# Two more comparisons in the rounding of an 8-bit quantiser, in a fused retention and BitLinear layer

## The chip, the cores and the metric

One Trainium2 chip, all 8 NeuronCores. Each core works on one of the eight batch rows; no core talks to another. The metric is the device time of the slowest core, in microseconds (us). Names of the engines: TensorE (PE in the profile; its weight loads are PEld), VectorE (DVE), ScalarE (ACT), GpSimd (POOL) and SyncE (SP), which issues DMAs.

## The reference

The layer is `x = x + layernorm(attn(layernorm(x)))`, then `x = x + layernorm(ffn(layernorm(x)))`, for x of shape 8 x 4096 x 1024 in float32. The attention half is a chunked linear attention with decay and plays no part in the change. The feed-forward half is:

```python
def act_quant(x):
    scale = 127.0 / jnp.clip(jnp.max(jnp.abs(x), axis=-1, keepdims=True), 1e-05)
    return jnp.clip(jnp.round(x * scale), -128, 127) / scale
def bit_linear(x, w):                      # weights are rounded to -1, 0, 1
    ...
    return jnp.einsum('bsd,hd->bsh', xq, wq)
h = bit_linear(x, w1)                      # 1024 -> 4096
h = depthwise_conv1d(h.transpose(0, 2, 1), conv_w, conv_b)
h = h.transpose(0, 2, 1)
h = jax.nn.silu(h)
return bit_linear(h, w2)                   # 4096 -> 1024
```

## The kernel before, in words

The program has three stages, each a block of its own, one after the other. The first is attention over 32 blocks of 128 tokens. The second rounds the weights w1 and w2 and transposes them. The third is the feed-forward half over 16 windows of 256 tokens, and it begins near 6390 us of the span. The change is in the third stage alone.

The third stage has two functions. `emit_mm1(n)` loads window n (line 901), normalises each of its two halves of 128 tokens, and quantises the half in four pieces of 256 columns. For each piece VectorE multiplies by the scale into `UU` (line 962), casts to the integer `II` (965), forms `DD5 = UU + 0.5 - II` (967), compares that with a threshold into `G1` (971), adds a second comparison into `UU` (974), adds up `UU - 1 + II` (977), and writes the scaled result into `XQTM` (981). TensorE then transposes the half (993), ScalarE copies it into `XQFM` (998), and after both halves TensorE multiplies with w1: 32 hidden chunks of 8 matmuls, 128x256 each (1016), each chunk copied out by ScalarE (1023).

`emit_tail(n)` takes the hidden rows of window n through the convolution and SiLU (1041 to 1057), finds the largest magnitude of each token (1061 to 1109), and broadcasts the scale into `SBCS` (1134). Then comes a loop over 32 hidden chunks, called "the loop" below. For each chunk VectorE runs six instructions on 128x256: the multiply into `UU` (1146), the cast (1149), `DD5` (1151), `G1` (1154), `UU` (1157), and the sum into `HQ` (1160). TensorE then runs four matmuls 128x512 on that chunk (1179). `HQ` has two halves, so VectorE may begin chunk c once the matmuls of chunk c-2 are done, and TensorE may begin chunk c once `HQ` of chunk c is written. After the loop VectorE takes the sums out of PSUM (`FFO`, 1199), normalises, adds the residual (1234), and the result is stored; the load of a later window waits for that store.

The order is written out by hand: `emit_mm1(0)`, and then for each n from 1 to 15 `emit_mm1(n)`, a copy of the edge columns (1258, waits for all of the first products of window n), and `emit_tail(n-1)`; at the end `emit_tail(15)`. Every engine works in that order. A helper (line 64) puts a drain before any instruction that reads or writes what an earlier one on the same engine wrote, so each of the six steps of a chunk waits for the one ahead of it.

Of the kernel before, what the change touches and what calls it, by code (L numbers as in the profile page):

```python
# [12 lines left out]
ALU = mybir.AluOpType  # L13
# [153 lines left out]
def build_program(T=4096):  # L167
# [55 lines left out]
    for n in ["T", "V", "S", "P", "SP", "SPd", "Pd", "xd0", "xd1", "td",  # L223
# [33 lines left out]
    p = Plan(nc, sems)  # L257
# [10 lines left out]
         reads=("xt",), writes=("DKVEB",), wait=[call])  # L268
    p.op("V", lambda v: v.tensor_copy(MASKB[:], ctab[:, 0:256]),
         reads=("ctab",), writes=("MASKB",))  # L270
    p.op("V", lambda v: v.tensor_copy(DQ2B[:, 0:1024], xt[:, 1024:2048]),
         reads=("xt",), writes=("DQ2B",))
    p.op("V", lambda v: v.tensor_copy(DQ2B[:, 1024:2048], x1t[:, 0:1024]),
         reads=("x1t",), writes=("DQ2B",))
    cast4 = p.op("V", lambda v: v.tensor_copy(GCTB[:], Sst[0:64, 0:2048]),
                 reads=("Sst",), writes=("GCTB",), inc=True)
# [13 lines left out]
    for c in range(16):  # L290
# [3 lines left out]
            reads=("WBIG", "GNCOL"), writes=("WBIG",),  # L294
# [12 lines left out]
    for b in range(NB):  # L307
# [18 lines left out]
             reads=("xt",), writes=("bn6",), wait=[x_ms])  # L326
        p.op("V", lambda v, xb=xb: v.bn_stats(bn6[:, 6:12], xb[:, 512:1024]),
             reads=("xt",), writes=("bn6",))
        p.op("V", lambda v: v.bn_aggr(bn2[:], bn6[:]),
             reads=("bn6",), writes=("bn2",))  # L330
        ve = p.op("V", lambda v, so=so: v.tensor_scalar(
            stats[:, so:so + 1], bn2[:, 1:2], EPS, None, op0=ALU.add),
            reads=("bn2",), writes=("stats",), inc=True)
        pw = p.op("P", lambda g, so=so: g.tensor_tensor(
            stats[:, so + 1:so + 2], stats[:, so:so + 1], NEGH[:, 0:1],
            op=ALU.pow), wait=[ve], inc=True)
# [3 lines left out]
            reads=("bn2", "stats"), writes=("stats",), wait=[pw], inc=True)  # L340
# [3 lines left out]
            reads=("xt", "stats"), writes=("ln1",), wait=[bc], inc=True)  # L344
# [5 lines left out]
        for c in range(8):  # L350
# [3 lines left out]
                reads=("ln1", "IDENT"), writes=("PT",),  # L354
# [3 lines left out]
                        reads=("PT",), writes=("ln1",), wait=[tms],  # L358
# [90 lines left out]
        if b > 0:  # L449
            sg_v = p.op("V", lambda v: v.tensor_mul(Sst[:], Sst[:], GCTB[:]),  # L450
                        reads=("Sst", "GCTB"), writes=("Sst",),
# [3 lines left out]
                         reads=("Sst",), writes=("Sbb",), wait=[sg_v],  # L455
# [5 lines left out]
        for wv_i, (src, dst, nm_s, nm_d, h0, rms_) in enumerate([  # L461
# [8 lines left out]
            for hh in range(8):  # L470
# [5 lines left out]
                           reads=(nm_s, "IDENT"), writes=("PT",),  # L476
# [417 lines left out]
    def emit_mm1(n):  # L894
# [12 lines left out]
        for jj in range(2):  # L907
            so = 32 * pb + 16 * jj
            xb = X1[:, jj * 1024:(jj + 1) * 1024]
            p.op("V", lambda v, xb=xb: v.bn_stats(bn6[:, 0:6],  # L910
                                                  xb[:, 0:512]),
                 reads=("X1T",), writes=("bn6",), wait=[x_ms])
            p.op("V", lambda v, xb=xb: v.bn_stats(bn6[:, 6:12],
                                                  xb[:, 512:1024]),
                 reads=("X1T",), writes=("bn6",))
            p.op("V", lambda v: v.bn_aggr(bn2[:], bn6[:]),
                 reads=("bn6",), writes=("bn2",))
            ve = p.op("V", lambda v, so=so: v.tensor_scalar(
                stats[:, so:so + 1], bn2[:, 1:2], EPS, None, op0=ALU.add),
                reads=("bn2",), writes=("stats",), inc=True)  # L920
            pw = p.op("P", lambda g, so=so: g.tensor_tensor(
                stats[:, so + 1:so + 2], stats[:, so:so + 1], NEGH[:, 0:1],
                op=ALU.pow), wait=[ve], inc=True)
            bc = p.op("V", lambda v, so=so: v.scalar_tensor_tensor(
                stats[:, so + 2:so + 3], bn2[:, 0:1], -1.0,
                stats[:, so + 1:so + 2], op0=ALU.mult, op1=ALU.mult),
                reads=("bn2", "stats"), writes=("stats",), wait=[pw],
                inc=True)
            lnw = [bc]
            lnm = p.op("S", lambda s, xb=xb, so=so: s.activation(  # L930
                LN3F[:], xb, AF.Identity, bias=stats[:, so + 2:so + 3],
                scale=stats[:, so + 1:so + 2]),
                reads=("X1T", "stats"), writes=("LN3F",), wait=lnw,
                inc=True)
            mx = p.op("V", lambda v, so=so: v.reduce_max(
                stats[:, so + 3:so + 4], LN3F[:], axis=AX.X,
                apply_absolute_value=True),
                reads=("LN3F",), writes=("stats",), wait=[lnm], inc=True)
            p.op("V", lambda v, so=so: v.tensor_scalar_max(
                stats[:, so + 3:so + 4], stats[:, so + 3:so + 4], 1e-5),  # L940
                reads=("stats",), writes=("stats",))
            p.drain("V")
            p.op("V", lambda v, so=so: v.reciprocal(
                stats[:, so + 4:so + 5], stats[:, so + 3:so + 4]),
                reads=("stats",), writes=("stats",))
            p.op("V", lambda v, so=so: v.tensor_scalar_mul(
                stats[:, so + 5:so + 6], stats[:, so + 4:so + 5], 127.0),
                reads=("stats",), writes=("stats",))
            sc_ms = p.op("V", lambda v, so=so: v.tensor_scalar_mul(
                stats[:, so + 6:so + 7], stats[:, so + 3:so + 4],  # L950
                1.0 / 127.0),
                reads=("stats",), writes=("stats",), inc=True)
            xq_ms = None
            for sp_ in range(4):
                lf = LN3F[:, sp_ * 256:(sp_ + 1) * 256]
                uwl = None
                if sp_ == 0:
                    uwl = [sc_ms]
                    prev_key = (n, 0) if jj == 1 else (n - 1, 1)
                    if prev_key in xq_evs:  # L960
                        uwl.append(xq_evs[prev_key])
                p.op("V", lambda v, lf=lf, so=so: v.tensor_scalar_mul(
                    UU[:], lf, stats[:, so + 5:so + 6]),
                    reads=("LN3F", "stats"), writes=("UU",), wait=uwl)
                p.op("V", lambda v: v.tensor_copy(II[:], UU[:]),
                     reads=("UU",), writes=("II",))
                p.op("V", lambda v: v.scalar_tensor_tensor(
                    DD5[:], UU[:], 0.5, II[:], op0=ALU.add,
                    op1=ALU.subtract),
                    reads=("UU", "II"), writes=("DD5",))  # L970
                p.op("V", lambda v: v.tensor_single_scalar(
                    G1[:], DD5[:], 1.0, op=ALU.is_ge),
                    reads=("DD5",), writes=("G1",))
                p.op("V", lambda v: v.scalar_tensor_tensor(
                    UU[:], DD5[:], 0.0, G1[:], op0=ALU.is_ge, op1=ALU.add),
                    reads=("DD5", "G1"), writes=("UU",))
                p.op("V", lambda v: v.scalar_tensor_tensor(  # L977
                    UU[:], UU[:], 1.0, II[:], op0=ALU.subtract, op1=ALU.add),
                    reads=("UU", "II"), writes=("UU",))
                xq_ms = p.op("V", lambda v, sp_=sp_, so=so:  # L980
                             v.tensor_scalar_mul(  # L981
                                 XQTM[:, sp_ * 256:(sp_ + 1) * 256], UU[:],
                                 stats[:, so + 6:so + 7]),
                             reads=("UU", "stats"), writes=("XQTM",),
                             inc=(sp_ == 3))
            bk = "A" if jj == 0 else "B"
            bank = ptA if jj == 0 else ptB
            wl2 = [xq_ms]
            if pt_free[bk] is not None:
                wl2.append(pt_free[bk])  # L990
            tms = None
            for c in range(8):
                tms = p.op("T", lambda t, bank=bank, c=c: t.transpose(  # L993
                    bank[:, c * 128:(c + 1) * 128],
                    XQTM[:, c * 128:(c + 1) * 128], IDENT[:]),
                    reads=("XQTM", "IDENT"), writes=("PT",),
                    wait=wl2 if c == 0 else None, inc=(c == 7))
            ev = p.op("S", lambda s, bank=bank, jj=jj: s.activation(  # L998
                XQFM[:].rearrange("p (c j2 nn) -> p c j2 nn", j2=2, nn=128)
                [:, :, jj, :],  # L1000
                bank[:, 0:1024].rearrange("p (c nn) -> p c nn", nn=128),
                AF.Identity),
                reads=("PT",), writes=("XQFM",), wait=[tms], inc=True)
            xq_evs[(n, jj)] = ev
            pt_free[bk] = ev
            tp_evs.append(ev)
# [22 lines left out]
    def emit_tail(n):  # L1029
# [111 lines left out]
        for c in range(32):  # L1141
            hq = HQ[:, (c % 2) * 256:(c % 2) * 256 + 256]
            wl = [sbc_ms]
            if c >= 2:
# [7 lines left out]
                DD5[:], UU[:], 0.5, II[:], op0=ALU.add, op1=ALU.subtract),  # L1152
                reads=("UU", "II"), writes=("DD5",))
            p.op("V", lambda v: v.tensor_single_scalar(  # L1154
                G1[:], DD5[:], 1.0, op=ALU.is_ge),
                reads=("DD5",), writes=("G1",))
            p.op("V", lambda v: v.scalar_tensor_tensor(  # L1157
                UU[:], DD5[:], 0.0, G1[:], op0=ALU.is_ge, op1=ALU.add),
                reads=("DD5", "G1"), writes=("UU",))
            hq_ms = p.op("V", lambda v, hq=hq: v.scalar_tensor_tensor(  # L1160
                hq, UU[:], 1.0, II[:], op0=ALU.subtract, op1=ALU.add),
                reads=("UU", "II"), writes=("HQ",), inc=True)
            last = None
            for jj in range(2):
# [162 lines left out]
```

How the kernel before makes its waits and increments, by code:

```python
    def wait(self, eng, ms):  # L70
        if ms is None:
            return
        if isinstance(ms, MS):
            ms = [ms]
        for m in ms:
            if m is None:
                continue
            sem = self.sems[m.eng]
            val = m.val
            if m.eng in ("SPd", "Pd"):
                val = self.e[m.eng[:-1]].dma_val
            self._emit(eng, lambda obj, s=sem, v=val: obj.wait_ge(s, v))
# [84 lines left out]
def build_program(T=4096):  # L167
# [493 lines left out]
        xw = [ln2_ms]  # L661
        if b >= 1:
            xw.append(x1_dma[b - 1])
        x1_ms = p.op("V", lambda v, x1b=x1b, xb=xb: v.tensor_add(
            x1b, xb, ln2b[:]),
            reads=("xt", "ln2b"), writes=("x1t",), wait=xw, inc=True)
        blk_end_V[b] = x1_ms
        x1_dma[b] = p.dma("SP", dx1[b * 128:(b + 1) * 128, :], x1b,
                          wait=[x1_ms], sem="x1d")
    p.op("SP", lambda s, v=p.e["SP"].dma_val: s.wait_ge(sems["SPd"], v))
    p.op("P", lambda g, v=p.e["P"].dma_val: g.wait_ge(sems["Pd"], v))
    for k in ("xd0", "xd1", "td", "x1d"):
        p.op("SP", lambda sp, k=k, v=p.dsem.get(k, 0): sp.wait_ge(
# [162 lines left out]
    p.dma("SP", W1T.rearrange("p (c n) -> p c n", n=4096),
          dw1t.rearrange("(c p) n -> p c n", p=128), wait=[last_store])
    p.dma("SP", W2T.rearrange("p (c n) -> p c n", n=1024),
          dw2t.rearrange("(c p) n -> p c n", p=128))
    p.op("SP", lambda s, v=p.e["SP"].dma_val: s.wait_ge(sems["SPd"], v))
    p.op("P", lambda g, v=p.e["P"].dma_val: g.wait_ge(sems["Pd"], v))
```

## Time and profile before

| | us |
|---|---|
| median of 3 runs | 12188.62 (12187.52 to 12189.19) |
| the profiled execution's own time | 12192.56 |
| its span, first to last instruction, core 6 | 12190.9 |
| TensorE matmul busy in the span | 6603.4 |
| VectorE busy in the span | 4081.5 |

The profile is of one execution, on the slowest of its eight cores, whose spans run from 12167.7 to 12190.9 us. Busy time is that of the instructions themselves; a drain or a wait for a semaphore counts as idle. Names in the profile leave buffer numbers out, so `DD5` reads as DD and `G1` as G.

### The profile page before, as it was taken

To read this page: it belongs to the slowest core of one execution; us is meant where nothing else is said; L and a number is where in the kernel's file an instruction comes from. 1 tells how busy PE (TensorE), PEld (TensorE's weight loads), DVE (VectorE), ACT (ScalarE), POOL (GpSimd) and SP (SyncE) were. 2 spreads that over 40 slices of the span, in tenths; PEclk is the share of its full clock that TensorE was granted. 3 is DMA by queue.
4 is the path that set the end of the run, shared out by engine and by line. 5 is a ranking of instruction groups with operands and counts; after the bars stand their busy time and mean duration, and the time that the engine had idled before them with its cause. 6 is when DMAs were issued, how large, how long until landed. Compare 5 with 4: busy or idle time off the path is not lost. (4 is left out here: it accounts for less than half of the span.)

```text
span 12190.9 us, 77982 instructions; the slowest of 8 cores (12167.7 to 12190.9 us)
## 1 busy us (share of the span) xinstructions
PE 6603.4 (54%) x14763; PEld 1580.5 (13%) x14907; DVE 4081.5 (33%) x9579; ACT 1116.2 (9%) x1794; POOL 225.8 (2%) x267
## 2 busy tenths in 40 slices
PE   3666666666666666664226445455445445445545
PEld 0111111111111111111001011111001111101110
DVE  1212111211121112112431554444554443554447
ACT  0010001000100000000110000110000110000110
POOL 0000000000000000000000000000000000000000
DMA  4000000000000000001540000000000000000000
GB/s 71 6 11 11 11 6 11 11 10 6 11 11 8 9 11 11 6 11 52 143 150 0 7 7 0 7 7 7 7 7 0 7 7 7 7 7 6 2 7 7
DMA packets 125347, 208.72 MB, mean 17 GB/s; under 512 B 78210, under 2 KB 78402, under 8 KB 121794
## 3 DMA queue, kind: packets, MB, share of 16 engines
q0 software_dynamic: 22256, 100.74, 3.1%
q1 hardware_dynamic: 102674, 102.98, 2.8%
q8 instruction: 194, 3.18, 0.1%
q14 instruction: 223, 1.83, 0.1%
HBM read 170.10 MB, written 50.33 MB: 18 GB/s over the span
## 5 line engine op out<-in xcount | busy, mean ns | idle before, releaser
L379 PE MATMUL PS<-WBIG,ln 128*128 128x512 bf16 x3008 | 1821.2, 605 | 340.4 <-issue 49.1
L1016 PE MATMUL PS<-XQFM,WBIG 128*128 128x256 bf16 x4096 | 1606.3, 392 | 366.9 <-ACT XQFM L998 21.8
L1179 PE MATMUL PS<-WBIG,HQ 128*128 128x512 bf16 x2000 | 1211.3, 606 | 318.7 <-DVE HQ L1160 99.0
L508 DVE TENSOR_TENSOR Ab<-PS,MASKB 128x256 bf16<-128x256 f32 x256 | 108.7, 425 | 1769.7 <-PE PS L496 1760.2
L632 PE MATMUL PS<-WBIG,og 128*128 128x512 bf16 x992 | 600.8, 606 | 145.3 <-ACT og L620 66.6
L1258 DVE COPY HT<-HT 128x32 bf16<-128x32 bf16 x15 | 3.6, 239 | 1908.0 <-ACT HT L1023 1908.0
L993 PE MATMUL PT<-IDENT,XQTM 128*128 128x128 bf16 x256 | 72.8, 284 | 1035.2 <-DVE XQTM L981 1017.0
L1085 PE MATMUL PT<-IDENT,RMX 128*128 128x128 bf16 x32 | 8.8, 275 | 1142.8 <-DVE RMX L1077 1141.5
L1016 PEld LDWEIGHTS PS<-XQFM,WBIG 128*128 128x128 bf16 x4096 | 424.5, 104 | 1547.1 <-issue 1547.1
L379 PEld LDWEIGHTS PS<-WBIG,ln 128*128 128x128 bf16 x3072 | 318.3, 104 | 1833.0 <-issue 1833.0
L614 PE MATMUL PT<-IDENT,og 128*128 128x128 bf16 x512 | 145.6, 284 | 514.8 <-DVE og L601 474.8
L351 PE MATMUL PT<-IDENT,ln 128*128 128x128 bf16 x256 | 72.4, 283 | 646.9 <-ACT ln L341 628.7
L1179 PEld LDWEIGHTS PS<-WBIG,HQ 128*128 128x128 bf16 x2048 | 212.3, 104 | 1314.2 <-issue 1314.2
L1023 ACT ACTIVATE HT<-PS 128x256 bf16<-128x256 f32 x512 | 197.9, 387 | 1765.7 <-PE PS L1016 1765.7
L640 DVE BATCH_NORM_STATS2 bn<-PS 128x6 f32<-128x512 f32 x32 | 22.4, 699 | 943.2 <-PE PS L632 943.2
L815 PE MATMUL PT<-IDENT,WTERN 128*128 128x128 bf16 x512 | 146.3, 286 | 295.7 <-ACT WTT L825 128.8
L411 DVE TENSOR_TENSOR ropem<-PS,ctab 128x512 bf16<-128x512 f32 x64 | 44.2, 691 | 769.3 <-PE PS L379 769.3
L526 PE MATMUL PS<-vtm,Ab 128*128 128x128 bf16 x512 | 146.7, 286 | 246.5 <-DVE Ab L508 215.3
L1057 ACT ACTIVATE HT<-CONVF 128x256 bf16<-128x256 bf16 x512 | 214.5, 419 | 616.3 <-DVE CONVF L1050 616.3
L1045 DVE SCALAR_TENSOR_TENSOR CONVF<-HT,CW,CONVF 128x256 bf16<-128x256 bf16 x512 | 247.9, 484 | 40.4 <-issue 2.8
L1050 DVE SCALAR_TENSOR_TENSOR CONVF<-HT,CW,CONVF 128x256 bf16<-128x256 bf16 x512 | 248.0, 484 | 39.8 <-issue 1.7
L1146 DVE TENSOR_TENSOR UU<-HT,SBCS 128x256 f32<-128x256 bf16 x512 | 217.6, 425 | 103.6 <-PE PS L1179 76.4
(162 smaller groups left out, 5577.7 us busy)
## 6 DMA issues: line engine op xcount, KB each, us to landing
WSTG<-w POOLq DMA_DIRECT2D x64, 512.0 KB, 4.2
WSTG<-w POOLq DMA_DIRECT2D x16, 2048.0 KB, 9.6
xt<-x SPq DMA_DIRECT2D x32, 512.0 KB, 4.9
x1s<-x1t SPq DMA_DIRECT2D x32, 512.0 KB, 3.0
X1T<-x1s SPq DMA_DIRECT2D x16, 1024.0 KB, 4.9
y<-OUTT POOLq DMA_DIRECT2D x16, 1024.0 KB, 4.3
ctab<-costab SPq DMA_DIRECT2D x32, 256.0 KB, 4.8
stab<-sintab SPq DMA_DIRECT2D x32, 256.0 KB, 4.9
```

The lines of the kernel that those rows point to most:

```text
L379: coff=coff: t.matmul(slot(si), ln1fm[:, c * 128:(c + 1) * 128], Wsrc[:, c * wmul + coff:c * wmul + coff + 512], start=(c == 0), stop=(c = ...
L526: sf=(b == 0): t.matmul(slot(osi)[:, hh * 128:(hh + 1) * 128], Ab[:, reg * 512 + hh * 128: reg * 512 + (hh + 1) * 128], vtm[:, hx * 128:(h ...
L614: tms = p.op("T", lambda t, bank=bank, hh=hh, c=c: t.transpose(bank[:, hh * 128:(hh + 1) * 128], og[:, c * 128:(c + 1) * 128], IDENT[:]), ...
L632: wms2 = p.op("T", lambda t, si=si, c=c, g_i=g_i: t.matmul(slot(si), og[:, c * 128:(c + 1) * 128], WO[:, c * 1024 + g_i * 512:c * 1024 + ( ...
L815: t.transpose(bank[:, k * 128:(k + 1) * 128], WTERN[:, c * 128:(c + 1) * 128], IDENT[:]),
L1016: mms = p.op("T", lambda t, si=si, c=c, hfc=hfc: t.matmul(slot(si)[:, 0:256], W1T[:, c * 4096 + hfc * 128:c * 4096 + (hfc + 1) * 128], XQF ...
L1023: lastev = p.op("S", lambda s, si=si, hfc=hfc, HT=HT: s.activation(hmid(HT, hfc, 1, 257), slot(si)[:, 0:256], AF.Identity), reads=("PS",), ...
L1045: p.op("V", lambda v, c=c, HT=HT, cb2=cb2: v.scalar_tensor_tensor(cb2, hmid(HT, c, 0, 256), CW[:, c * 3:c * 3 + 1], cb2, op0=ALU.mult, op1 ...
L1050: v.scalar_tensor_tensor(cb2, hmid(HT, c, 1, 257), CW[:, c * 3 + 1:c * 3 + 2], cb2, op0=ALU.mult, op1=ALU.add),
L1057: s.activation(hmid(HT, c, 1, 257), cb2, AF.Silu),
L1146: p.op("V", lambda v, c=c, HT=HT: v.tensor_mul(UU[:], hmid(HT, c, 1, 257), SBCS[:]), reads=(HTnm[pb], "SBCS"), writes=("UU",), wait=wl)
L1179: hq=hq: t.matmul(slot(si), hq[:, jj * 128:(jj + 1) * 128], W2T[:, c * 1024 + g_i * 512: c * 1024 + (g_i + 1) * 512], start=(c == 0), stop ...
```

## The change

In both places where VectorE rounds, two comparisons are added. Before, the integer was corrected by two comparisons of `DD5` (with 1 and with 0) and a subtraction of 1. Now four comparisons are added up (with -1, 0, 1 and 2), and 2 is subtracted. `DD5` lies between -0.5 and 1.5 whichever way the cast rounds, so the comparison with -1 always gives one, that with 2 always zero, and the sum is what it was.

```diff
@@ emit_mm1, for each piece of 256 columns
-                    G1[:], DD5[:], 1.0, op=ALU.is_ge),
+                    G1[:], DD5[:], -1.0, op=ALU.is_ge),
                     reads=("DD5",), writes=("G1",))
                 p.op("V", lambda v: v.scalar_tensor_tensor(
                     UU[:], DD5[:], 0.0, G1[:], op0=ALU.is_ge, op1=ALU.add),
                     reads=("DD5", "G1"), writes=("UU",))
                 p.op("V", lambda v: v.scalar_tensor_tensor(
-                    UU[:], UU[:], 1.0, II[:], op0=ALU.subtract, op1=ALU.add),
+                    G1[:], DD5[:], 1.0, UU[:], op0=ALU.is_ge, op1=ALU.add),
+                    reads=("DD5", "UU"), writes=("G1",))
+                p.op("V", lambda v: v.scalar_tensor_tensor(
+                    UU[:], DD5[:], 2.0, G1[:], op0=ALU.is_ge, op1=ALU.add),
+                    reads=("DD5", "G1"), writes=("UU",))
+                p.op("V", lambda v: v.scalar_tensor_tensor(
+                    UU[:], UU[:], 2.0, II[:], op0=ALU.subtract, op1=ALU.add),
                     reads=("UU", "II"), writes=("UU",))
@@ emit_tail, for each of 32 chunks
-                G1[:], DD5[:], 1.0, op=ALU.is_ge),
+                G1[:], DD5[:], -1.0, op=ALU.is_ge),
...
+            p.op("V", lambda v: v.scalar_tensor_tensor(
+                G1[:], DD5[:], 1.0, UU[:], op0=ALU.is_ge, op1=ALU.add),
+                reads=("DD5", "UU"), writes=("G1",))
+            p.op("V", lambda v: v.scalar_tensor_tensor(
+                UU[:], DD5[:], 2.0, G1[:], op0=ALU.is_ge, op1=ALU.add),
+                reads=("DD5", "G1"), writes=("UU",))
             hq_ms = p.op("V", lambda v, hq=hq: v.scalar_tensor_tensor(
-                hq, UU[:], 1.0, II[:], op0=ALU.subtract, op1=ALU.add),
+                hq, UU[:], 2.0, II[:], op0=ALU.subtract, op1=ALU.add),
```

VectorE's queue before, one chunk of the loop in `emit_tail` and the start of the next:

```order
L1146 TENSOR_TENSOR UU<-HT,SBCS 128x256
L1149 CAST II<-UU 128x256
L1151 SCALAR_TENSOR_TENSOR DD<-UU,II 128x256
L1154 TENSOR_SCALAR G<-DD 128x256
L1157 SCALAR_TENSOR_TENSOR UU<-DD,G 128x256
L1160 SCALAR_TENSOR_TENSOR HQ<-UU,II 128x256
L1146 TENSOR_TENSOR UU<-HT,SBCS 128x256
```

The same place in VectorE's queue of the changed kernel, whose line numbers are higher by six ahead of the two new rows and by twelve behind them:

```order
L1152 TENSOR_TENSOR UU<-HT,SBCS 128x256
L1155 CAST II<-UU 128x256
L1157 SCALAR_TENSOR_TENSOR DD<-UU,II 128x256
L1160 TENSOR_SCALAR G<-DD 128x256
L1163 SCALAR_TENSOR_TENSOR UU<-DD,G 128x256
L1166 SCALAR_TENSOR_TENSOR G<-DD,UU 128x256
L1169 SCALAR_TENSOR_TENSOR UU<-DD,G 128x256
L1172 SCALAR_TENSOR_TENSOR HQ<-UU,II 128x256
L1152 TENSOR_TENSOR UU<-HT,SBCS 128x256
```

Two rows stand between the comparison at 1163 and the write of `HQ`. Each reads what the row ahead of it wrote, so each also brings a drain. The second place is one piece of 256 columns in `emit_mm1`, on VectorE, before:

```order
L962 TENSOR_SCALAR UU<-LN3F,stats 128x256
L965 CAST II<-UU 128x256
L967 SCALAR_TENSOR_TENSOR DD<-UU,II 128x256
L971 TENSOR_SCALAR G<-DD 128x256
L974 SCALAR_TENSOR_TENSOR UU<-DD,G 128x256
L977 SCALAR_TENSOR_TENSOR UU<-UU,II 128x256
L981 TENSOR_SCALAR XQTM<-UU,stats 128x256
```

And now, on VectorE:

```order
L962 TENSOR_SCALAR UU<-LN3F,stats 128x256
L965 CAST II<-UU 128x256
L967 SCALAR_TENSOR_TENSOR DD<-UU,II 128x256
L971 TENSOR_SCALAR G<-DD 128x256
L974 SCALAR_TENSOR_TENSOR UU<-DD,G 128x256
L977 SCALAR_TENSOR_TENSOR G<-DD,UU 128x256
L980 SCALAR_TENSOR_TENSOR UU<-DD,G 128x256
L983 SCALAR_TENSOR_TENSOR UU<-UU,II 128x256
L987 TENSOR_SCALAR XQTM<-UU,stats 128x256
```

Two rows came in here as well, at 977 and 980. No other engine's rows move, and nothing changes in the first two stages.

## Rows read from the trace of the kernel before

**Rows 1.** The cores: span and mean granted clock, slowest core.

```profile
core 6: 12190.9 us, clock 1.000
```

**Rows 2.** The page, part 1: busy time, share of the span, instructions.

```profile
PE 6603.4 (54%) x14763; PEld 1580.5 (13%) x14907; DVE 4081.5 (33%) x9579; ACT 1116.2 (9%) x1794; POOL 225.8 (2%) x267
```

**Rows 3.** Waits, third stage: who waited for whom, us in total, times, longest.

```profile
DVE HT L1258 <- ACT HT L1023: 1908.0, 15, 127.3
...
PE PT L993 <- DVE XQTM L981: 1017.0, 32, 90.9
...
PE PS L1179 <- DVE HQ L1160: 99.0, 317, 4.3
...
DVE UU L1146 <- PE PS L1179: 76.4, 290, 0.8
...
DVE FFO L1199 <- PE PS L1179: 49.9, 16, 3.4
```

**Rows 4.** Timeline of TensorE, one window: start, us, what, count, idle before.

```profile
8271.17 5.44 PE L1179 MATMUL PS<-WBIG,HQ 128*128 128x512 bf16 x8 [0.30 <-DVE HQ L1160]
8276.87 5.44 PE L1179 MATMUL PS<-WBIG,HQ 128*128 128x512 bf16 x8 [0.26 <-DVE HQ L1160]
...
8345.50 2.67 PE L1179 MATMUL PS<-WBIG,HQ 128*128 128x512 bf16 x4 [0.18 <-DVE HQ L1160]
...
8413.22 2.85 PE L993 MATMUL PT<-IDENT,XQTM 128*128 128x128 bf16 x8 [17.61 <-DVE XQTM L981]
8417.45 2.73 PE L1016 MATMUL PS<-XQFM,WBIG 128*128 128x256 bf16 x6 [1.37 <-ACT XQFM L998]
```

**Rows 5.** Timeline of VectorE, the same window's loop: beginning and end.

```profile
8253.65 0.42 DVE L1146 TENSOR_TENSOR UU<-HT,SBCS 128x256 f32<-128x256 bf16 x1 [0.15 <-DVE SBCS L1134]
...
8255.90 0.43 DVE L1160 SCALAR_TENSOR_TENSOR HQ<-UU,II 128x256 bf16<-128x256 f32 x1
8256.42 0.42 DVE L1146 TENSOR_TENSOR UU<-HT,SBCS 128x256 f32<-128x256 bf16 x1
...
8261.81 0.43 DVE L1160 SCALAR_TENSOR_TENSOR HQ<-UU,II 128x256 bf16<-128x256 f32 x1
8262.35 0.43 DVE L1146 TENSOR_TENSOR UU<-HT,SBCS 128x256 f32<-128x256 bf16 x1
...
8344.85 0.42 DVE L1160 SCALAR_TENSOR_TENSOR HQ<-UU,II 128x256 bf16<-128x256 f32 x1
8348.34 1.60 DVE L1199 TENSOR_SCALAR FFO<-PS,stats 128x512 f32<-128x512 f32 x2 [3.06 <-PE PS L1179]
```

**Rows 6.** VectorE's groups by form, third stage: count, busy, mean ns, idle before.

```profile
L1160 DVE SCALAR_TENSOR_TENSOR HQ<-UU,II 128x256 bf16<-128x256 f32 x512 | 217.7, 425 | 39.8 <-issue 1.7
L1146 DVE TENSOR_TENSOR UU<-HT,SBCS 128x256 f32<-128x256 bf16 x512 | 217.6, 425 | 103.6 <-PE PS L1179 76.4 <-DVE HQ L1160 3.2 <-DVE SBCS L1134 2.5
L1151 DVE SCALAR_TENSOR_TENSOR DD<-UU,II 128x256 f32<-128x256 f32 x512 | 217.5, 425 | 40.9 <-issue 3.4
L1157 DVE SCALAR_TENSOR_TENSOR UU<-DD,G 128x256 f32<-128x256 f32 x512 | 217.3, 424 | 40.0 <-issue 2.7
...
L1149 DVE CAST II<-UU 128x256 int32<-128x256 f32 x512 | 150.4, 294 | 39.0 <-issue 1.3
L1154 DVE TENSOR_SCALAR G<-DD 128x256 f32<-128x256 f32 x512 | 150.2, 293 | 40.8 <-issue 2.0
...
L974 DVE SCALAR_TENSOR_TENSOR UU<-DD,G 128x256 f32<-128x256 f32 x128 | 54.3, 424 | 9.8 <-issue 0.4
...
L1234 DVE TENSOR_TENSOR OUTT<-X1T,FFO 128x1024 bf16<-128x1024 f32 x32 | 39.2, 1225 | 48.9 <-ACT FFO L1224 48.9
```

**Rows 7.** TensorE's groups by form, whole third stage, then the first stage's largest.

```profile
L1016 PE MATMUL PS<-XQFM,WBIG 128*128 128x256 bf16 x4096 | 1606.3, 392 | 366.9 <-ACT XQFM L998 21.8 <-issue 2.4
L1179 PE MATMUL PS<-WBIG,HQ 128*128 128x512 bf16 x2000 | 1211.3, 606 | 318.7 <-DVE HQ L1160 99.0 <-issue 81.2
...
L379 PE MATMUL PS<-WBIG,ln 128*128 128x512 bf16 x3008 | 1821.2, 605 | 340.4 <-issue 49.1 <-ACT ln L356 46.0
```

## The prediction

> **What bounds the kernel now.** I began with the cores and part 1 of the page, to see whether one engine fills the span. None does: TensorE is busy 54% of it and VectorE 33% [rows 2]. So what VectorE does more of can be hidden in one place and exposed in another, and each place has to be read by itself. Next I read the waits of the third stage, since the change is there alone. They show that the two engines mostly take turns. VectorE waits 1908.0 us, 15 times, until the first products of a window are out; TensorE waits 1017.0 us, 32 times, for `XQTM` [rows 3]. Only in the loop of `emit_tail` do both work together, and there each waits a little for the other: TensorE 99.0 us for `HQ`, VectorE 76.4 us for the matmuls [rows 3]. So I then read the loop of one window on both engines.
>
> In that loop VectorE needs 2.68 us from the start of a chunk to the end of its `HQ` (8253.65 to 8255.90 + 0.43), and starts the next one 0.09 us later when nothing holds it, at a pitch of 2.77 us [rows 5]. TensorE's four matmuls take 2.67 us, and two chunks come every 5.70 us, a pitch of 2.85 us [rows 4]. Neither engine alone sets 2.85. The two halves of `HQ` let two chunks travel round the ring VectorE, TensorE, VectorE. One lap is 2.68 + 2.67 us of work and 0.35 us of hand-over (what is missing to 5.70), and half a lap is the pitch. The three limits stand close together: 2.67 for TensorE, 2.77 for VectorE, 2.85 for the ring.
>
> The sixteen loops together take 1524.7 us: the six groups of VectorE are busy 1170.7 us with 304.1 us idle ahead of them [rows 6], and it waits 49.9 us more for the last matmuls of each window [rows 3]. That is 95.3 us a window; the one in the timeline took 94.69 [rows 5].
>
> **The change, part by part.** Nothing is removed. Two thresholds and the subtracted constant have other values; a constant sits inside its instruction, and the comparison of `DD5` with 1 (293 ns) stays one comparison with a number [rows 6]. I cost this at nothing. If a number could matter, the same operation with 0.5 and with 0 as its first number, at 425 and 424 ns [rows 6], would show it.
>
> Added are two instructions for each chunk and each piece. Both read two float32 tiles of 128x256 and write a third, which is the operation and the shape of the row with `DD` and `G`: 424 ns, in both functions [rows 6]. The idle time ahead of one is 40.0 us over 512, or 78 ns, and 9.8 over 128, or 77 ns [rows 6]; that is the drain, with its share of short stalls for issue. One added instruction costs VectorE 0.502 us. The bounds from the nearest rows: 293 ns for a comparison with one input tile, below, and 425 ns for the slowest two-input row of this shape, above. Since operation, shape and types are all those of the 424 ns row, I take that one.
>
> In `emit_mm1` there are 16 windows x 2 halves x 4 pieces x 2 = 256 of them, 128.5 us. What could lie beside them? The transposes wait for `XQTM` of their half, 17.61 us of idle time ahead of the second half, and the first products begin right behind the second transposes [rows 4]. This happens 32 times in 32 [rows 3]. It holds for window 1 too, which stands behind window 0 on every queue, since ScalarE reaches its normalisation only after all of window 0's copies. So all 128.5 us are on the path. The store and load between two windows come ahead of this piece and only move with it.
>
> In the loop there are 16 x 32 x 2 = 1024 of them, 514.0 us on VectorE. There I compare the three limits again. TensorE stays at 2.67 us. The ring becomes (3.68 + 2.67 + 0.35) / 2 = 3.35 us. VectorE becomes 2.77 + 1.00 = 3.77 us, and is the bound by 0.42 us. So VectorE stops waiting for the matmuls, and gets that wait back. The wait is 76.4 us in 290 cases [rows 3], but an unheld start also has a gap of 0.11 us (8261.81 + 0.43 to 8262.35) [rows 5]; 290 of those, 31.9 us, stay. Recovered are 44.5 us, with bounds of 0 and 76.4. The cover on the other side, TensorE's, is paid for already: its four matmuls now end about 1.1 us before the next `HQ`, where they waited 0.18 to 0.30 us [rows 4]. The wait for the last matmuls of a window (3.06 us ahead of `FFO` [rows 5]) stays. Nothing is queued behind the loop on VectorE that another engine could have begun earlier: `FFO` needs the last matmul, and SyncE's load needs the store.
>
> Sum: 128.5 + 514.0 - 44.5 = 598 us. The profiled execution took 12192.56 us, span 12190.9 and 1.7 around it; with 598 it is 12790.6. The median of the runs shown is 3.9 us below the profiled one, which gives **12787 us**.
>
> **The rivals.** *The hand-over stays* (12831). If the loop were a strict relay and VectorE's wait did not go, all 514.0 us would be added to what is there: 642.5 in sum. For it speaks that both engines wait for each other today. Against it, the ring falls 0.42 us short of VectorE's own pitch.
>
> *The added operations run at half rate* (13129). Two-input float32 work costs (1225 - 425) / 768 = 1.04 ns an element [rows 6], so 256 elements are 267 ns and 158 are fixed. If the new ones took two cycles where the old took one, each would need 267 ns more, and 1280 of them 342 us. It would be so if reading a tile that was just written, or the swapped tiles (`DD` and `UU` into `G`), were slower. Against it: every one of the three two-input rows reads a tile that was just written, and all are at 424 to 425. [...]
>
> *The pieces in `emit_mm1` are hidden* (12658). That would leave 469.5. Against it stand the 32 waits named above.
>
> [...]
>
> **How the numbers follow.** The forecast gets 88%. The hand-over gets 5%, half rate 3%, hidden pieces 2%, the faster pace 1%, and 1% is for what I don't see. Within the forecast the recovered wait is the widest term: with all 76.4 us it is 12755, with none 12831. The price of an added instruction moves it by 1.3 us for each ns. The range reaches from 12760 to 12815, most of the way to both ends; what lies outside is about 2 in 10. A measurement of this kernel can tell about 0.2% from no change, 24 us. Only the faster pace lies below that (1%), 1% is left for no change, and 98% for slower.
>
> **What would show it.** In the changed kernel's profile, two new groups of VectorE in the loop with 512 instructions each at 424 ns and 78 ns idle, and two with 128; line 1152 waiting for TensorE 0 times where 1146 did 290 times; TensorE waiting about 1.1 us for `HQ` ahead of nearly each of 512 chunks, some 500 to 560 us where it was 99.0; the pitch of a chunk at 3.77 us and the loop of a window at 124.6; TensorE's wait for `XQTM` longer by 128 us, 4.0 for each of 32 halves. The forecast is wrong if an added row takes clearly more or less than 0.502 us, if VectorE still waits in the loop, or if the span of the first two stages changes.

## The result, and the profile after

| | before | changed |
|---|---|---|
| median, us (8 runs each) | 12188.90 | 12773.22 |
| lowest to highest | 12187.11 to 12191.94 | 12770.17 to 12778.30 |
| profiled execution | 12192.56 | 12769.45 |
| its span | 12190.9 | 12767.9 |

The ratio is 1.0479, with a 95% interval of 1.0468 to 1.0491. The changed kernel is 584 us slower; forecast were 598, and 12773 lies within the range of 12760 to 12815.

The cores and part 1 of the changed kernel's page answer to [rows 1, 2]:

```profile
core 7: 12767.9 us, clock 1.000
...
PE 6695.3 (52%) x14907; PEld 1590.7 (12%) x14907; DVE 4625.7 (36%) x10859; ACT 1117.7 (9%) x1794; POOL 225.8 (2%) x267
```

VectorE has 1280 instructions more and is busy 544 us longer, which is 425 ns for each. TensorE's busy time is no guide: the trace of before has 14763 of its matmuls where the changed kernel's has 14907.

Next, the waits of the changed kernel's third stage (who waited for whom, us in total, times, longest), which answer to [rows 3]:

```profile
DVE HT L1270 <- ACT HT L1029: 1907.9, 15, 127.3
...
PE PT L999 <- DVE XQTM L987: 1149.2, 32, 93.7
...
PE PS L1191 <- DVE HQ L1172: 624.6, 512, 5.1
...
DVE FFO L1211 <- PE PS L1191: 49.9, 16, 3.4
```

Three things are to be seen. VectorE's wait for the first products is what it was. TensorE's wait for `XQTM` has grown by 132.2 us, 4.1 for each of 32 halves. And the loop now has one direction only: TensorE waits for `HQ` at every one of 512 chunks, while no wait of the multiply (line 1152) for TensorE is left; before, there were 290.

The timeline of VectorE, second chunk of a window's loop and the start of the third (start, us, what), answers to [rows 5]:

```profile
8405.21 0.42 DVE L1152 TENSOR_TENSOR UU<-HT,SBCS 128x256 f32<-128x256 bf16 x1
...
8407.44 0.42 DVE L1166 SCALAR_TENSOR_TENSOR G<-DD,UU 128x256 f32<-128x256 f32 x1
8407.94 0.43 DVE L1169 SCALAR_TENSOR_TENSOR UU<-DD,G 128x256 f32<-128x256 f32 x1
8408.44 0.43 DVE L1172 SCALAR_TENSOR_TENSOR HQ<-UU,II 128x256 bf16<-128x256 f32 x1
8408.96 0.42 DVE L1152 TENSOR_TENSOR UU<-HT,SBCS 128x256 f32<-128x256 bf16 x1
```

The chunks start 3.75 us apart, and the new pair fills 1.00 of that. TensorE in the same loop, which answers to [rows 4]:

```profile
8412.83 2.67 PE L1191 MATMUL PS<-WBIG,HQ 128*128 128x512 bf16 x4 [1.08 <-DVE HQ L1172]
8416.59 2.67 PE L1191 MATMUL PS<-WBIG,HQ 128*128 128x512 bf16 x4 [1.09 <-DVE HQ L1172]
```

The four matmuls still take 2.67 us, and a wait of 1.08 to 1.09 us stands ahead of each four. Last, the groups by form (count, busy and mean ns, idle before), which answer to [rows 6, 7]:

```profile
L1169 DVE SCALAR_TENSOR_TENSOR UU<-DD,G 128x256 f32<-128x256 f32 x512 | 217.9, 426 | 39.2 <-issue 1.3
L1166 DVE SCALAR_TENSOR_TENSOR G<-DD,UU 128x256 f32<-128x256 f32 x512 | 217.8, 425 | 38.9 <-issue 0.9
L1152 DVE TENSOR_TENSOR UU<-HT,SBCS 128x256 f32<-128x256 bf16 x512 | 217.4, 425 | 50.6 <-DVE HQ L1172 3.5 <-DVE SBCS L1140 2.5
...
L980 DVE SCALAR_TENSOR_TENSOR UU<-DD,G 128x256 f32<-128x256 f32 x128 | 54.5, 426 | 9.9 <-issue 0.4
...
L977 DVE SCALAR_TENSOR_TENSOR G<-DD,UU 128x256 f32<-128x256 f32 x128 | 54.5, 426 | 9.9 <-issue 0.4
...
L1022 PE MATMUL PS<-XQFM,WBIG 128*128 128x256 bf16 x4096 | 1608.2, 393 | 364.9 <-ACT XQFM L1004 21.8 <-issue 2.2
L1191 PE MATMUL PS<-WBIG,HQ 128*128 128x512 bf16 x2048 | 1242.0, 606 | 748.0 <-DVE HQ L1172 624.6
```

The added rows are 425 to 426 ns long, with 76 to 77 ns idle ahead. The idle time ahead of the multiply went from 103.6 us to 50.6.

To compare kernels below I use two lengths read from start times. *The loops* is the sum, over the 16 windows of the profiled core, from the first multiply to `FFO`. *The third stage* runs from the first instruction of `emit_mm1(0)` on VectorE to the last instruction of the core, median of the eight cores; its start, counted from the first instruction of the core, is a median of the eight cores too. These lengths come from one execution of each kernel, the medians in us from all of its runs.

| | loops | third stage | its start | median, us | against its own before |
|---|---|---|---|---|---|
| before | 1522.2 | 5797.5 | 6385.7 | 12188.9 | |
| changed | 1982.2 | 6391.9 | 6369.3 | 12773.2 | +584.3 |
| e1, pieces alone | 1520.7 | 5929.1 | 6375.5 | 12311.3 | +128.3 |
| e2, loop alone | 1984.8 | 6260.2 | 6359.3 | 12629.5 | +446.5 |
| e3, one, drain gone | 1643.7 | 5923.6 | 6371.9 | 12305.5 | +122.5 |
| e3b, one | 1727.5 | 6005.4 | 6381.4 | 12397.3 | +214.1 |
| e4, covered | 1524.6 | 5804.7 | 6360.9 | 12175.2 | -7.8 |
| r3_before | 1477.4 | 5758.5 | 6374.4 | 12140.3 | -42.7 |
| r3_after | 1991.2 | 6401.3 | 6364.9 | 12774.7 | +591.7 |
| d1_before | 1509.7 | 5788.2 | 6369.4 | 12171.0 | -12.2 |
| d1_after | 1892.9 | 6304.7 | 6361.1 | 12675.5 | +492.3 |
| c16_counts | 1894.7 | 6305.4 | 6358.4 | 12674.9 | +491.9 |
| v_magic | 1441.0 | 5433.5 | 6364.9 | 11808.7 | -374.3 |

The kernel before took 12183.0 to 12183.2 us in the runs shared with the experiments, 6 us less than beside the changed kernel above, so each experiment is compared with its own before.

### The profile page after: what moved, and what is told of

It reads as the page before. It is cut to its first block, busy times and chain, and to the rows that moved or that the text cites. A ratio compares the mean times of both kernels' runs of the same rounds, so it can differ in the third digit from the quotient of the medians.

```text
span 12767.9 us, 80686 instructions; the slowest of 8 cores (12752.1 to 12767.9 us)
## 1 busy us (share of the span) xinstructions
PE 6695.3 (52%) x14907; PEld 1590.7 (12%) x14907; DVE 4625.7 (36%) x10859; ACT 1117.7 (9%) x1794; POOL 225.8 (2%) x267
## 4 chain that ended last, share of the span: by engine, by line
DVE 21%; PE 14%; issue 7%; DVEq 6%; DMA 1%; ACT 1%; POOL 0%; ACTq 0%; POOLq 0%; SPq 0%
PE PS L1022 13%; DVEq L64 6%; DVE CONVF L1051 2%; DVE UU L1169 2%; DVE G L1166 2%; DVE UU L1152 2%; DVE DD L1157 2%; DVE UU L1163 2%; DVE CONVF L1047 1%; DVE II L1155 1%; DVE G L1160 1%; PE PT L999 1%; DMA X1T<-x1s 1%; DMA y<-OUTT 1%; DVE UU L980 0%
## 5 line engine op out<-in xcount | busy, mean ns | idle before, releaser
L379 PE MATMUL PS<-WBIG,ln 128*128 128x512 bf16 x3072 | 1862.7, 606 | 298.8 <-ACT ln L356 45.9
L1191 PE MATMUL PS<-WBIG,HQ 128*128 128x512 bf16 x2048 | 1242.0, 606 | 748.0 <-DVE HQ L1172 624.6
L543 DVE TENSOR_TENSOR otm<-PS,DQ2B 128x512 bf16<-128x512 f32 x128 | 88.5, 691 | 442.5 <-PE PS L536 434.8
```

What stands on the lines that cost most here:

```text
L379: coff=coff: t.matmul(slot(si), ln1fm[:, c * 128:(c + 1) * 128], Wsrc[:, c * wmul + coff:c * wmul + coff + 512], start=(c == 0), stop=(c = ...
L1191: hq=hq: t.matmul(slot(si), hq[:, jj * 128:(jj + 1) * 128], W2T[:, c * 1024 + g_i * 512: c * 1024 + (g_i + 1) * 512], start=(c == 0), stop ...
```

## The experiments

**One half of the change at a time.** e1 has the new lines in `emit_mm1` only, e2 in the loop only. The "relay theory" below is the prediction's rival in which the hand-over stays; the "ring theory" is the forecast.

```diff
 # e1: in emit_mm1 alone; e2: in emit_tail alone
-                G1[:], DD5[:], 1.0, op=ALU.is_ge),
+                G1[:], DD5[:], -1.0, op=ALU.is_ge),
...
+                G1[:], DD5[:], 1.0, UU[:], op0=ALU.is_ge, op1=ALU.add),
...
+                UU[:], DD5[:], 2.0, G1[:], op0=ALU.is_ge, op1=ALU.add),
...
```

> The kernel before with the two added comparisons in emit_mm1 alone (256 instructions). Exposed theory: 256 x 0.502 us = 128.5 us on the path, so 12317 us, and TensorE's wait for XQTM longer by 4.0 us for each of 32 halves. Hidden theory: some of these pieces lie beside TensorE's products and it comes out at 12189 to 12250. If the untouched first two stages also get shorter, as they were in the changed kernel by some 10 us, the total is 5 to 10 us less and the third stage alone shows 128.

> The kernel before with the two added comparisons in the loop of emit_tail alone (1024 instructions). Ring theory: VectorE becomes the bound and gets its wait for the matmuls back: +460 us in the loops (28.7 a window, as the changed kernel's profile has it), 12649, less up to 10 if the first stages get shorter. Relay theory (the hand-over wait stays): +514, 12703.

e1 measured a ratio of 1.0106 (1.0091 to 1.0121), e2 1.0367 (1.0350 to 1.0385). The third stage grew by 131.6 and 462.7 us, in sum 594.3; in the changed kernel it grew by 594.4. So within the third stage the two halves add up and do not touch each other. In the medians they are 128.3 and 446.5, in sum 574.8, 10 us less than the changed kernel's 584.3: the first two stages moved, and the account of the sum below comes back to that. e2 came out at 12629.5 us, 10 below the lowest that its ring theory allowed; its own before was 6 lower than expected, and its third stage began 26 us earlier than in the trace of before. The waits of e1:

```profile
PE PT L999 <- DVE XQTM L987: 1149.1, 32, 94.2
...
DVE UU L1152 <- PE PS L1185: 77.5, 288, 0.8
```

The pieces are wholly exposed: TensorE's wait for `XQTM` is that of the changed kernel, and the loop's balance is untouched, with 288 waits where there were 290. The hidden theory falls. e2 has the loops at +462.6, not +514, and no wait of the multiply for TensorE is left: the relay theory falls too.

**One comparison in the loop instead of two.** The first try also changed what the last sum is written to, which I had not thought through.

```diff
 # e3, in the loop, against the kernel before
-                G1[:], DD5[:], 1.0, op=ALU.is_ge),
+                G1[:], DD5[:], -1.0, op=ALU.is_ge),
...
+            p.op("V", lambda v: v.scalar_tensor_tensor(
+                G1[:], DD5[:], 1.0, UU[:], op0=ALU.is_ge, op1=ALU.add),
+                reads=("DD5", "UU"), writes=("G1",))
...
-                hq, UU[:], 1.0, II[:], op0=ALU.subtract, op1=ALU.add),
-                reads=("UU", "II"), writes=("HQ",), inc=True)
+                hq, G1[:], 2.0, II[:], op0=ALU.subtract, op1=ALU.add),
+                reads=("G1", "II"), writes=("HQ",), inc=True)
 # e3b: the added line keeps the sum in UU, and HQ is read from there
+                UU[:], DD5[:], 1.0, UU[:], op0=ALU.is_ge, op1=ALU.add),
+                reads=("DD5", "UU"), writes=("UU",))
...
+                hq, UU[:], 2.0, II[:], op0=ALU.subtract, op1=ALU.add),
```

> One comparison added in the loop instead of two (512 instructions; the one with 2, which is always zero, is left out, the values are the same). Ring theory: VectorE's chunk goes from 2.77 to 3.27 us, the ring to (3.18 + 2.67 + 0.35) / 2 = 3.10; VectorE is the bound with the first added instruction already, which recovers the whole wait: 257 - 53 = +204 us, 12393, and VectorE waits for matmuls 0 times. The second added instruction then costs its full 257. Relay theory: each costs 257, 12446. Threshold theory (the wait goes only when VectorE is far behind): between 12393 and 12446 with part of the 290 waits left.

e3 came to +122.5 us, less than any theory had. The groups by form of e3 show why:

```profile
L1163 DVE SCALAR_TENSOR_TENSOR HQ<-G,II 128x256 bf16<-128x256 f32 x512 | 217.9, 425 | 42.8 <-issue 5.5
...
L1146 DVE TENSOR_TENSOR UU<-HT,SBCS 128x256 f32<-128x256 bf16 x512 | 215.7, 421 | 6.3 <-DVE SBCS L1134 2.9 <-PE PS L1182 1.5
```

The helper also puts a drain before an instruction that writes what an earlier one reads; that is the drain between `HQ`, which reads `UU`, and the next chunk's multiply, which writes it. Now `HQ` is read from `G1`, so the multiply has nothing to wait for and the helper puts no drain there. The multiply starts 0.34 us after `HQ` started (8301.53 to 8301.87), while `HQ` is still running, in place of 0.52 us:

```profile
8301.53 0.43 DVE L1163 SCALAR_TENSOR_TENSOR HQ<-G,II 128x256 bf16<-128x256 f32 x1
8301.87 0.42 DVE L1146 TENSOR_TENSOR UU<-HT,SBCS 128x256 f32<-128x256 bf16 x1
```

> Once more one comparison added in the loop instead of two, now with the sum kept in UU, so that the drain between HQ and the next chunk's multiply stays (in the first try it was gone, which hid the answer). Ring theory: the first added instruction recovers the whole wait of VectorE: the sixteen loops go from 1522 to 1522 + 257 - 53 = 1726 us, the kernel +204. Relay theory: 1779, +257. A pitch of 3.25 us and no wait of the multiply for TensorE would bear out the first.

With the drain kept, e3b's loops came to 1727.5 us, +205.3 where 204 were expected. The whole kernel came to +214.1 (ratio 1.0176, 1.0160 to 1.0191), of which 207.9 are in the third stage. Its waits have no row of the multiply for TensorE at all, and TensorE waits at all 512 chunks:

```profile
PE PS L1182 <- DVE HQ L1163: 370.8, 512, 4.5
```

From e3b to e2 the second comparison costs 257.3 us in the loops, its full 512 x 0.502. So the first one earns back all of VectorE's wait, and the second nothing.

**The same instructions under cover.** e4 leaves both roundings as they were and puts 80 of the added instructions a window where VectorE waits for the first products.

```diff
         prevHT, curHT = HTS[(n - 1) % 2], HTS[n % 2]
+        for _ in range(40):
+            p.op("V", lambda v: v.scalar_tensor_tensor(
+                G1[:], DD5[:], 1.0, UU[:], op0=ALU.is_ge, op1=ALU.add),
+                reads=("DD5", "UU"), writes=("G1",))
+            p.op("V", lambda v: v.scalar_tensor_tensor(
+                UU[:], DD5[:], 2.0, G1[:], op0=ALU.is_ge, op1=ALU.add),
+                reads=("DD5", "G1"), writes=("UU",))
```

> The kernel before with 80 of the added instructions a window (1200 in all, on scratch tiles, results unused) placed on VectorE ahead of the edge copy at line 1258, where VectorE waits 127 us for the first products. 80 x 0.502 = 40 us fit in that wait. Cover theory: the third stage does not change (within 5 us), though VectorE is busy 500 us more; so the change costs what it does because of where it stands. Rival, contention: the instructions slow ScalarE's copies or TensorE by reading on-chip memory, and the third stage grows by more than 10 us. If a longer VectorE program is what made the first two stages of the changed kernel about 10 us shorter, they are shorter here as well and the total is about 12179; otherwise 12189.

The ratio is 0.9994 (0.9985 to 1.0003), no difference. The waits of e4:

```profile
DVE HT L1265 <- ACT HT L1023: 1309.4, 15, 87.8
```

VectorE's wait fell from 1908.0 us by 598.6, 39.9 a window, and the third stage grew by 7.2; the median is 7.8 lower all the same, since the first two stages were shorter again. So 1200 of the instructions cost nothing to speak of here, and 1280 of them cost 594 us in their real places. The 7.2 are a little over the 5 that I allowed; neither contention nor issue stalls were separated.

**Three parts of `HQ` instead of two.** This loosens the ring and nothing else.

```diff
-    HQ = s3_("HQ", (128, 512), BF16)
+    HQ = s3_("HQ", (128, 768), BF16)
...
-            hq = HQ[:, (c % 2) * 256:(c % 2) * 256 + 256]
+            hq = HQ[:, (c % 3) * 256:(c % 3) * 256 + 256]
             wl = [sbc_ms]
-            if c >= 2:
-                wl.append(mm2_ms[c - 2])
+            if c >= 3:
+                wl.append(mm2_ms[c - 3])
```

> The kernel before with three parts of HQ instead of two, nothing else. Ring theory: the ring's limit falls to (2.68 + 2.67 + 0.35) / 3 = 1.90 us, VectorE's own pitch of 2.77 is the bound in place of 2.85 to 2.88: the loop of a window goes from 95.1 to about 91.9 and the kernel is 50 us faster, 12139; VectorE waits for matmuls in few cases or none. Rival, VectorE or TensorE already sets the pitch and the waits are only jitter: less than 10 us gained, 12180 to 12189.

> The changed kernel with three parts of HQ. Ring theory: VectorE is the bound at 3.75 us a chunk and never waits, so a third part brings nothing: 12773, within 3 us. Rival: if the ring still had a share, it would gain 10 us or more.

On the kernel before, the ratio is 0.9964 (0.9951 to 0.9977), 42.7 us; the loops lose 44.8. On the changed kernel it brings nothing: 1.0486 (1.0468 to 1.0503) beside 1.0479; its loops even read 9 us longer, 0.5%, and the reason is open. The multiply's waits for TensorE in r3_before:

```profile
DVE UU L1146 <- PE PS L1179: 1.3, 3, 0.4
```

290 waits have become 3. The ring was the limit before, and is not after the change. What limits the loop of r3_before is not separated: VectorE's own pitch and TensorE's, taken up again below, are both 2.77 us.

**The drain behind `HQ`, taken away on purpose.** What spoiled e3 makes a second test of the same thing. It shortens VectorE's own pitch, by the 0.18 us that e3 showed, and leaves the lap from a multiply to the end of its `HQ` as it is, 2.68 us on average in both.

```diff
 # d1_before (d1_after: the same with the comparison with 2, and 2.0 subtracted)
-                UU[:], DD5[:], 0.0, G1[:], op0=ALU.is_ge, op1=ALU.add),
-                reads=("DD5", "G1"), writes=("UU",))
+                G1[:], DD5[:], 0.0, G1[:], op0=ALU.is_ge, op1=ALU.add),
+                reads=("DD5", "G1"), writes=("G1",))
...
-                hq, UU[:], 1.0, II[:], op0=ALU.subtract, op1=ALU.add),
-                reads=("UU", "II"), writes=("HQ",), inc=True)
+                hq, G1[:], 1.0, II[:], op0=ALU.subtract, op1=ALU.add),
+                reads=("G1", "II"), writes=("HQ",), inc=True)
```

> The kernel before with the sum of the comparisons written to G1 in place of UU in the loop, so that HQ is read from G1 and the next chunk's multiply into UU needs no drain behind HQ. On VectorE this takes about 0.17 us a chunk off its own pitch (2.77 to 2.60), but nothing off the lap from a chunk's multiply to the end of its HQ. Ring theory: the lap sets the pitch, so the kernel stays at its time within 10 us and VectorE's wait for the matmuls grows by some 80 us. VectorE-bound theory: 512 x 0.17 = 87 us faster.

> The same edit in the changed kernel: the last sum is written to G1, and no drain stands behind HQ. VectorE is the bound there, so the whole 0.17 us a chunk is gained: 87 us less in the loops (1982 to about 1895, as in the kernel with bf16 counts, which had the same effect with it), the kernel some 87 us faster than the changed one. If it stays at the changed kernel's time, VectorE is not the bound, or the gain with bf16 counts came from their type.

d1_before gained 12.2 us (0.9990, 0.9980 to 0.9999), a little over the 10 allowed and far from 87. The waits of d1_before:

```profile
DVE UU L1146 <- PE PS L1179: 67.2, 249, 0.7
```

By name the wait did not grow, it fell from 76.4 us. But idle time is no measure here, since an unheld multiply now starts before `HQ` has ended. Counted from the start of `HQ` to the start of the next multiply, and beyond the 0.34 us (before, 0.52) of an unheld one, VectorE's hold grew from 53 us to 126, by 73 where some 80 were expected. This run alone would leave a loop bound by TensorE open, which would not have gained either; against that stands r3_before, where the loops lost 44.8 us with TensorE's work unchanged. d1_after gained 89.3 us in its loops, and measured 1.0404 (1.0386 to 1.0421): 492 us over the kernel before, where the changed kernel is 584 over it. One edit, two kernels: where the ring is the limit it is worth 12, where VectorE is, 89.

**The type of the counts.** c16_counts is the changed kernel with `G1` in bf16 and the sums of comparisons in a new bf16 tile `CN`, in both places.

```diff
-    G1 = s3_("G1", (128, 256))
+    G1 = s3_("G1", (128, 256), BF16)
+    CN = s3_("CN", (128, 256), BF16)
...
-                UU[:], DD5[:], 2.0, G1[:], op0=ALU.is_ge, op1=ALU.add),
+                CN[:], DD5[:], 2.0, G1[:], op0=ALU.is_ge, op1=ALU.add),
...
-                hq, UU[:], 2.0, II[:], op0=ALU.subtract, op1=ALU.add),
+                hq, CN[:], 2.0, II[:], op0=ALU.subtract, op1=ALU.add),
```

> The changed kernel with G1 and the sums of comparisons held in bf16 (a new tile CN; counts of 0 to 4 are exact), so that the two added operations read one float32 and one bf16 tile instead of two float32. [...]

The run asks whether the price of these operations depends on the type of what they read. I had expected that it does not: 425 ns each, as in the changed kernel's rows, and 12773 us within 10. It took 12674.9 us in its only run, 492 over the kernel before where the changed kernel is 584 over it, and 98 below what I had expected. The groups by form of c16_counts:

```profile
L1170 DVE SCALAR_TENSOR_TENSOR CN<-DD,G 128x256 bf16<-128x256 f32 x512 | 217.8, 425 | 39.6 <-issue 1.3
...
L1167 DVE SCALAR_TENSOR_TENSOR G<-DD,CN 128x256 bf16<-128x256 f32 x512 | 217.8, 425 | 39.9 <-issue 1.7
...
L1153 DVE TENSOR_TENSOR UU<-HT,SBCS 128x256 f32<-128x256 bf16 x512 | 214.5, 419 | 3.6 <-DVE SBCS L1141 2.3
```

The operations take 425 ns with one bf16 source, and 425 to 426 with two float32 ones in the changed kernel, so the type of a source made no difference to them. The gain has another cause: `HQ` is read from `CN`, and the drain behind it is gone; the idle time ahead of the multiply is 3.6 us, where it was 50.6. The loops of c16_counts and of d1_after, whose `G1` and counts are float32, agree within 2 us.

**A shorter rounding.** v_magic replaces both roundings.

```diff
+MAGIC = 12582912.0
...
 # emit_mm1, for the seven instructions of a piece
+                p.op("V", lambda v, lf=lf, so=so: v.tensor_scalar(
+                    UU[:], lf, stats[:, so + 5:so + 6], MAGIC,
+                    op0=ALU.mult, op1=ALU.add),
...
+                xq_ms = p.op("V", lambda v, sp_=sp_, so=so: v.tensor_scalar(
+                    XQTM[:, sp_ * 256:(sp_ + 1) * 256], UU[:], MAGIC,
+                    stats[:, so + 6:so + 7],
+                    op0=ALU.subtract, op1=ALU.mult),
...
 # the loop, for the five instructions behind the multiply
+            hq_ms = p.op("V", lambda v, hq=hq: v.tensor_scalar(
+                hq, UU[:], MAGIC, MAGIC, op0=ALU.add, op1=ALU.subtract),
```

> A shorter rounding in place of the kernel before's: the value plus 12582912 minus 12582912 in float32, two instructions with two operations each per piece in emit_mm1 instead of seven, and two per chunk in the loop instead of six. [...] Expectation from the rows: emit_mm1 loses 128 x (3.09 - 0.86) = 285 us; in the loop VectorE needs about 0.87 us, so TensorE is the bound with four matmuls at a start-to-start of 0.688, 2.75 us a chunk and 91.5 a window with the ends: 58 us gained. Sum 12189 - 343 = 11846. Rival: with VectorE far ahead the ring (0.87 + 2.67 + 0.35) / 2 = 1.9 is no limit, but TensorE still waits about 0.2 at every chunk for its semaphore, and only the 285 are gained: 11904.

It is faster than both kernels: 11808.7 us, ratio 0.9693 (0.9679 to 0.9708), 374.3 us gained where 343 were expected. The waits of v_magic:

```profile
DVE UU L1133 <- PE PS L1155: 954.3, 480, 2.5
...
PE PS L1155 <- DVE HQ L1136: 30.6, 16, 2.0
```

The roles in the loop are reversed. VectorE waits at 480 chunks, and TensorE only for the first of each window. So this run shows TensorE's own pitch, in the timeline of one window's 32 chunks:

```profile
9126.33 88.64 PE L1155 MATMUL PS<-WBIG,HQ 128*128 128x512 bf16 x128 [1.94 <-DVE HQ L1136]
```

Less the last chunk's 2.67 us, that is 2.77 us for each of 31 chunks. The loops lost 81.2 us, where I had expected 58; the rest of the third stage's 364 is in the pieces, 283, where 285 were expected. The last 10 us are in the first two stages. The rival, a wait of TensorE at every chunk, falls.

## Why the prediction was right

*The price of one added instruction.* Forecast 0.502 us from the row with `DD` and `G` [rows 6]. Measured 0.502 in both new rows of the loop (217.8 + 38.9 and 217.9 + 39.2 over 512), and 257.3 us for 512 of them between e3b and e2. The two new rows of `emit_mm1` have 426 ns and 77.

*The pieces in `emit_mm1`.* Forecast 128.5 us, all exposed. Measured 128.3 in e1's medians, 131.6 in its third stage; TensorE's wait for `XQTM` grew by 132.2. The 3 us between forecast and stage are not explained.

*The loop.* Forecast was that VectorE becomes the bound with a pitch of 3.77 us, and that its wait comes back. The pitch is 3.75 in the timeline, 3.78 on average over all chunks, the waits of the multiply for TensorE are 0, and the ring's part in the pitch of before is shown by r3_before, d1_before and e3b. The term that was off in size is the wait recovered: 44.5 us forecast, 53.0 measured (103.6 - 50.6). I had worked it out from the 290 waits that the view names, and an unheld gap of 0.11 us; the unheld gap is 0.09, and starts that the view did not name had been held a little too. The loops grew by 460.0, where 514.0 - 44.5 = 469.5 were forecast. A window took 123.9 us, not 124.6.

*The three limits.* I read one of them wrongly. The 2.67 us are the length of four matmuls and not TensorE's pitch: where two chunks follow each other without a wait, the eight matmuls take 5.44 us [rows 4], so the second four start 2.77 us after the first, as in v_magic. TensorE's own pitch was thus as long as VectorE's, 0.08 under the ring's. It cost the forecast nothing, since VectorE's 3.77 is 1 us above it. And the ring's 2.85 was no forecast of its own: I had set the hand-over of 0.35 us to what was missing to the measured pitch. That the ring was the limit rested on the waits on both sides, and was shown by the runs, by the third part of `HQ` above all.

*TensorE's wait for `HQ`.* I said 500 to 560 us, and it is 624.6. The first chunk of each window is in it, 16 waits of up to 5.1 us and 77 us in sum, which the view of before had put down to issue and not to `HQ`, so I left them out. The others have 548 us, 1.10 for each, where about 1.1 was forecast.

*The sum.* 598 forecast, 594.4 in the third stage, 584.3 in the medians. The 594.4 owe some of their closeness to errors that offset each other: the loops grew by 9.5 less than forecast, the pieces and the rest of the stage by 6 more. The difference between the last two is in the first two stages, whose code did not change: the third stage began at 6369.3 us in place of 6385.7. These 16.4 us are between one execution of each kernel, 5 of them in the first stage and 11 in the second. I had said that this would prove the forecast wrong; it took 10 us off it in the medians, and leaves the account of the third stage as it is. In the experiments the start lies between 6358.4 and 6381.4. It is at 6369.3 or earlier in all kernels with 1024 or more added instructions, but also in v_magic, which has fewer than before, and at 6369.4 in d1_before, which has as many as before; so the length of VectorE's program is not shown to be the cause. What moves it is open.

*The rivals.* The hand-over that stays would have given 12831: e2 and e3b exclude it. Half rate: the added rows are at 425 to 426 ns with two float32 sources, and at 425 with one in bf16 (c16_counts). Hidden pieces: e1. TensorE's faster pace, to which the prediction gives 1%: its matmuls of 512 columns are at 606 ns and those of 256 at 393 in the changed kernel, 0.83 ns for each further column, while the granted clock reads 1.000. In all thirteen traces these groups stand at 605 to 607 ns and at 392 to 393, at a granted clock of 1.000; no run shows a faster pace.

## What to carry to other kernels

Where two engines hand buffers round, write down three numbers before costing an edit: each engine's own pitch, from start to start, and the lap divided by the number of buffers (here 2.77 us for each engine, and 2.85). Then write them down again with the edit: what is added to one engine counts whole in its own pitch, and divided by the number of buffers in the lap. The cost is the largest of the three after less the largest before: here 3.77 - 2.85 = 0.92 us a chunk by the forecast, and 460.0 / 512 = 0.90 measured. Once the engine's own pitch is the largest, each further instruction costs its full price, as the second comparison did between e3b and e2 (257.3 us for 512). No run here added so little that the lap stayed the largest, so the share that an edit has in the lap is my estimate. Idle time ahead of an instruction is better compared with the same instruction unheld than counted from the waits that have a name (53.0 us against 44.5 here); and in this program a row's drain goes with the tile it writes, so an experiment that renames a tile may take a drain away with it, as e3 did (0.52 us from `HQ` to the next multiply became 0.34).

## What the runs showed that I had not expected

The drain behind the write of `HQ`, between two VectorE instructions of 425 ns, cost 0.18 us of start-to-start time (0.52 us with it in the kernel before, 0.34 without in e3). Leaving it out by writing the sum to another tile is worth 89 us of the changed kernel's loops. And the traces of two kernels can differ by 16 us in stages whose code is the same, and their medians by 10.
